# A causal mask added by TensorE in the score bank, and maxima without a mask on VectorE

**Profile.** The page is one execution under the profiler, slowest core; times in us unless marked ns, Lnnn a source line. Parts: engine busy times, 40 slices in busy tenths (PEclk is TensorE's granted clock), DMA queues, the critical chain, the costliest instruction groups (busy, mean ns, idle before and its releaser), DMA issues. The chain is left out here.

```text
span 521.7 us, 14781 instructions; the slowest of 8 cores (513.5 to 521.7 us)
## 1 busy us (share of the span) xinstructions
PE 424.6 (81%) x5802; PEld 256.2 (49%) x5802; DVE 341.3 (65%) x805; ACT 284.2 (54%) x413; POOL 139.2 (27%) x297
## 2 busy tenths in 40 slices
PE   1689666977877506799996999999999999997666
PEld 0689633555545405699992333333334433433245
DVE  3645354343444005999757889999999999874065
ACT  3457441354264703656541245787777787897523
POOL 1322017321232322754300220222521010000156
PEclk9989955598599958999996559999999999999799
DMA  7778758466734242012565202315001110100012
GB/s 214 172 198 191 207 114 182 95 131 160 141 81 83 57 84 63 10 34 82 138 167 150 69 24 64 94 30 147 4 2 25 24 25 1 25 3 18 18 32 72
DMA packets 57181, 44.76 MB, mean 86 GB/s; under 512 B 14104, under 2 KB 51192, under 8 KB 57112
## 3 DMA queue, kind: packets, MB, share of 16 engines
q1 hardware_dynamic: 57112, 43.82, 34.8%
HBM read 26.95 MB, written 13.11 MB: 77 GB/s over the span
## 5 line engine op out<-in xcount | busy, mean ns | idle before, releaser
L1342 ACT ACTIVATE causal_probs<-causal_s_bank 128x1024 f32<-128x1024 f32 (+3 forms) x160 | 138.9, 895 | 42.4 <-PE causal_s_bank L1121 22.5
L1402 DVE TENSOR_REDUCE causal_part<-causal_m_bank 128x1 f32<-128x512 f32 x192 | 118.8, 682 | 9.4 <-PE causal_m_bank L1240 7.9
L1240 PE MATMUL causal_m_bank<-key_rows,query_rows 48*128 48x512 f16 (+1 forms) x320 | 105.9, 395 | 10.0 <-DVE causal_part L1402 4.7
L1121 PE MATMUL causal_s_bank<-query_rows,key_rows 52*128 52x256 f16 (+3 forms) x640 | 98.8, 267 | 0.9 <-DMA query_rows<-causal_top_rows 0.2
L1189 PE MATMUL causal_o_bank<-causal_probs,causal_V 128*17 128x256 f32 (+3 forms) x1280 | 93.3, 366 | 0.7 <-ACT o_sb L1318 0.6
L1398 DVE CUSTOM_DVE_ANT_0 causal_junk<-causal_m_bank,masks 128x256 bf16<-128x256 f32 (+1 forms) x128 | 63.7, 552 | 6.8 <-PE causal_m_bank L1240 6.3
L1392 DVE TENSOR_REDUCE window_part<-window_m_bank 128x4 f32<-128x512 f32 x64 | 41.0, 683 | 38.2 <-PE window_m_bank L1231 38.2
L1121 PEld LDWEIGHTS causal_s_bank<-query_rows,key_rows 52*128 52x128 f16 x640 | 36.7, 96 | 56.2 <-issue 27.4
L1240 PEld LDWEIGHTS causal_m_bank<-key_rows,query_rows 48*128 48x128 f16 x320 | 27.6, 95 | 42.1 <-DVE causal_part L1402 23.2
L285 POOL TENSOR_TENSOR at<-at,inv 64x1024 f32<-64x1024 f32 (+1 forms) x12 | 21.7, 1806 | 95.9 <-DMA inv<-attn_inv 95.9
L1220 PE MATMUL window_m_bank<-window_mask_m,window_eyes 64*128 64x512 bf16 x64 | 24.1, 494 | 18.3 <-DVE window_part L1392 14.5
(11 more groups left out here) (160 smaller groups left out, 722.4 us busy)
## 6 DMA issues: line engine op xcount, KB each, us to landing
window_V<-values SPq DMA_DIRECT2D x16, 272.0 KB, 5.4
values<-first_v_rows SPq DMA_DIRECT2D x8, 272.0 KB, 5.3
values<-middle_v_rows SPq DMA_DIRECT2D x8, 272.0 KB, 3.1
causal_V<-values SPq DMA_DIRECT2D x8, 272.0 KB, 4.5
X<-in_x SPq DMA_DIRECT2D x8, 256.0 KB, 8.3
q_parts<-first_parts SPq DMA_DIRECT2D x8, 256.0 KB, 5.1
k_parts<-first_parts SPq DMA_DIRECT2D x8, 256.0 KB, 5.0
at<-o_sb SPq DMA_DIRECT2D x32, 64.0 KB, 3.3
```

What stands on the lines that cost most here:

```text
L1121: last = pe.matmul(bank[:, off:GW], KA[rows, at, PAD + kb * P:PAD + (kb + 1) * P], QA[rows, at, PAD + g * GW + off:PAD + (g + 1) * GW], st ...
L1240: last = pe.matmul(bank_of("job", i + a)[:, h * n:(h + 1) * n], QA[rows, at + h, PAD + t * P:PAD + (t + 1) * P], KA[rows, at + h, PAD + c ...
L1342: act.activation(probs[:, u % PROBS, HE * half:HE * (half + 1), off:GW], s_bank[:, n_half % 2, :, off:GW], ACT.Exp, scale=exp_scale).then_ ...
L1402: ins = dve.tensor_reduce(part[:, j, t, c:c + 1], bank[:, 0:n], AX, ALU.max)
```

**Starting point.**

| what | value |
| --- | --- |
| median of 3 runs | 523.81 us (522.38 to 527.35) |
| the profiled execution, its own time | 523.48 us |
| span of its slowest core | 521.7 us |
| TensorE (PE) busy | 424.6 us (81%) |
| VectorE (DVE) busy | 341.3 us (65%) |
| ScalarE (ACT) busy | 284.2 us (54%) |
| GpSimd (POOL) busy | 139.2 us (27%) |
| plain causal maxima (L1402) | 192, 118.8 us busy |
| masked causal maxima (L1398) | 128, 63.7 us busy |
| matmuls of the causal maxima (L1240) | 320, 105.9 us busy |

**Reference program.**

```python
q = split_heads(x @ Wq) + pos[None, None]      # 16 heads of 16
k = split_heads(x @ Wk) + pos[None, None]
v = split_heads(x @ Wv)
scores = jnp.einsum('bhqd,bhkd->bhqk', q, k) * DIM_K ** (-0.5)
causal_mask = jnp.triu(jnp.ones((S, S), dtype=bool), k=1)
scores = jnp.where(causal_mask[None, None], m_inf, scores)
attn = jax.nn.softmax(scores, axis=-1)
out = jnp.einsum('bhqk,bhkd->bhqd', attn, v)
```

**Patch.** The mask as a matmul, the maxima plain.

A bf16 copy of the last 256 mask columns is made by ScalarE at the start of the stage. In a diagonal chunk TensorE multiplies it by the identity, on top of the scores in the bank, once for every head. VectorE then takes a plain maximum, for two heads of 256 keys in one instruction. The first job waits for the copy.

```diff
-    MASKS = 4 if windows else 2
+    MASKS = 4 if windows else 3
...
+        if not windows:
+            mask_b = m.sb("mask_b", [P, TK], BF16)
...
-        junk = m.sb("junk", [P, 2, BANK], BF16)
...
-                    if windows and not i:
+                    if not i:
                         pe.wait_ge(mask_set, MASKS)
...
-                                                 start=True, stop=True)
+                                                 start=True, stop=(c != t * TK // BANK))
+                                if c == t * TK // BANK:
+                                    last = pe.matmul(bank_of("job", i + a)[:, (h + 1) * n - TK:(h + 1) * n],
+                                                     w["ident_b"][:], mask_b[:], start=False, stop=True)
...
+                    act.activation(mask_b[:], mask_q[:, BANK - TK:BANK], ACT.Copy).then_inc(mask_set, 1)
...
-                            for h in range(heads):
-                                ins = dve.tensor_tensor_reduce(
-                                    junk[:, n_job % 2, h * n:(h + 1) * n], bank[:, h * n:(h + 1) * n],
-                                    mask_q[:, BANK - n:BANK], 1.0, LOWEST, ALU.add, ALU.max, part[:, j + h, t, c:c + 1])
+                            ins = dve.tensor_reduce(part[:, j:j + heads, t, c], bank[:, 0:heads * n].rearrange(
+                                "p (h n) -> p h n", h=heads), AX, ALU.max)
```

**Outcome.** New time over old: 1.060, so slower.

The changed kernel takes 557.89 us (median of 4, 556.98 to 558.47); beside it the kernel before took 525.58 us (median of 4). The ratio is 1.060, 95% interval 1.0564 to 1.0637: the change makes the kernel 6% slower, some 32 us.

A forecast was written before the change was run, and what follows sets the result against it. The prediction took TensorE and VectorE as both nearly full in causal attention, VectorE pacing slightly more. About 19 us added, 10 absorbed and 2.5 saved made some 6 us slower: 530 us, range 520 to 538.

The forecast's parts named there:

- The side: Whole kernel: slower by over 1% given 0.50, within 1% 0.36, faster by over 1% 0.14.
- the cost of the masks: TensorE in causal attention: 128 new matmuls of 256 columns on all 128 rows, estimated at 14 to 25 us.
- The lower bound, columns alone: TensorE's mask matmuls: 0.11 us each, the growth of a matmul from 256 to 512 columns, at least 14 us.
- the overlap of scores and chunks: TensorE: score and maxima matmuls, on half the rows each, start together; a mask between ends that, cost 14 to 25 us.
- absorbed in TensorE's waits: TensorE's weight loads waited 12.6 us for diagonal chunks; these waits were to absorb 10 us of the added time.
- save 2.5 us: VectorE's diagonal maxima: thirty-two pairs of 256 keys go from 0.68 to 0.61 us each, about 2.5 us saved.
- whether VectorE set the pace in a larger share than TensorE: Causal attention: both engines nearly full, VectorE pacing a slightly larger share, as TensorE's weight loads waited 12.6 us.
- The rival: Causal attention: VectorE alone sets the pace, masks fit TensorE's waits, 2.5 us saved, 521 us; no separate chance given.

**Why the prediction was wrong.**

It said slower, 530 us with a range of 520 to 538; the kernel takes 557.89 us. The side was right, the loss forecast, some 6 us, was five times too small.

The main cause: each of the 128 mask matmuls uses all 128 rows of TensorE's array, in a stream where score matmuls and the maxima's matmuls, on 64 rows each, run beside each other. With the mask matmuls on 64 rows alone, as many and of as many columns (though they mask only half of the queries), the kernel took 528.88 us, 1.0026 of the kernel before (0.9979 to 1.0072); on all rows it is 1.060. With the mask matmuls left out it took 527.45 us, 0.9987.

The step that failed is the cost of the masks, put at 14 to 25 us, with 19 in the sum. In the causal stage, from the first matmul of the maxima to the last copy of the outputs, they added 36.5 us to TensorE's busy time in the mean of the eight cores (202.0 to 238.5), 0.29 a mask. The lower bound, columns alone, was sound as such: 64 columns in place of 256 brought the ratio from 1.060 to 1.042, about 9 us for three quarters of the columns. The prediction saw that a mask between them ends the overlap of scores and chunks, but gave that at most 11 us, 0.09 a mask, with no row behind the number. In the timeline, one slot (scores and two chunks of maxima, up to the product with the values) took 1.35 us with two masks against 0.66 without, 0.35 a mask. The mask starts 0.32 us after the start of its chunk, the next matmul 0.21 us after the mask, and what ran beside now runs behind; with masks on half the rows these were 0.23 and 0.08 us. The Trainium skill, TensorEngine Tiling (Array Packing), Key Properties, says that a change of the tiling mode, not just of the tile, drains the TensorE; the trace agrees, with these gaps around a mask on all rows, and with 22.0 us that the weight loads of such masks waited behind nothing that the profile names, a wait that half-row masks don't have.

The other terms. Ten us were to be absorbed in TensorE's waits. This was too much: the stage grew by 30.8 us (218.6 to 249.4) where TensorE's busy time in it grew by 36.5, so 5.7 us were absorbed. VectorE was to save 2.5 us by taking two heads in one maximum. With the mask matmuls left out its busy time fell by 3.3 us, but that kernel ran at 0.9987 of the kernel before (0.9956 to 1.0018), so that interval leaves it 2.3 us of the time at most. In the one profiled execution of each the causal stage was 2.4 us shorter, and VectorE's waits for the maxima's matmuls 2.3 us longer (14.9 to 17.2, means of the cores). Whether the saving was there, and whether VectorE set the pace in a larger share than TensorE, stays open. The rival, masks that fit wholly into TensorE's waits, at 521 us, doesn't hold for masks on 128 rows; with masks on 64 rows the loss is gone, but no saving shows.

Not separated: how the fixed price divides between the emptying of the array, the loads that can't be hidden, and the order in which scores queue behind the mask. Not tried: half-row masks that cover all 128 queries, and masks on all rows put at another place of the slot, next to the products with the values, which use all rows too.

**What to carry to other kernels.**

Price a matmul that is put into a stream by what runs beside its place, not by its columns: one that used the whole array among matmuls on half of it held up both halves here, and cost 0.29 us on average, 0.35 in one slot, where its columns are worth 0.11. Given the rows of its neighbour alone, it was nearly free (0.045 us in such a slot), though each then did half of the work. And before work is moved off an engine that looks full, try the gain alone: here VectorE's plain maxima without any mask matmul took 0.9987 of the time before, so there was at most 2.3 us to gain.

**What the runs showed of the hardware.**

A mask matmul on 128 rows among matmuls on 64 rows cost 0.27 us in its slot with 64 columns and 0.35 us with 256, but 0.045 us with 256 columns on 64 rows: most of its price didn't come from its columns. A maximum over 512 keys took VectorE the same time as one result or as two results of 256 keys each: with the mask matmuls left out, 64 of the one and 32 of the other took 680 ns on average, and the single ones elsewhere 681.
